# One loop over the middle quads, with the decision under a condition, and another way through the setup

## The edit

In `quads` the outer and the inner loop become one loop of 56 iterations over the middle quads, each with one body. Whether a quad decides is a condition on the loop's counter, taken on VectorE around the decision; on ScalarE the wait for the edges stands in every quad of the loop. In the setup the input `in_rows` and the power over 64 columns on GpSimd are gone; the scale, which stands one per partition, is spread over 32 columns, turned in 32 x 32 blocks and copied into rows by VectorE (19 linked instructions become 27). ScalarE issues the constants' DMAs, SyncE begins with x, and ScalarE waits for the setup ahead of its first instruction on the attention mask instead of ahead of everything.

```diff
 class Quad:
-    def __init__(self, o, rep, image=None):
-        self.o, self.rep, self.image = o, rep, image
+    def __init__(self, o, rep, image=None, before=None, within=None):
+        self.o, self.rep, self.image, self.within = o, rep, image, within
+        self.before = image - 1 if before is None and image is not None else before
...
-        with eng.Fori(2, images) as n:
-            body(Quad(n * QUADS, 2 * QUADS))
-            body(Quad(n * QUADS + 1, 2 * QUADS + 1, n))
-            with eng.Fori(2, QUADS) as q:
-                body(Quad(n * QUADS + q, 2 * QUADS + 2))
+        with eng.Fori(2 * QUADS, total) as q:
+            body(Quad(q, 2 * QUADS, (q - 1) // QUADS, (q - QUADS - 1) // QUADS, q % QUADS == 1))
...
         @block.sync
-            for dst, src in ((w_rest, w1t), (w2, w2r), (params, par)):
-                sp.dma_start(dst[:, :], src).then_inc(consts_in, 16)
-            sp.dma_start(rows[:, :, :].rearrange("p n k -> p (n k)"), rows_in).then_inc(consts_in, 16)
...
         @block.gpsimd
-            pool.wait_ge(setup_dve, 4)
+            pool.wait_ge(setup_dve, 2)
             nc.gpsimd.tensor_tensor(norm[:, 2:4], norm[:, 0:2], norm[:, 6:8], ALU.pow).then_inc(setup_pool, 1)
-            nc.gpsimd.tensor_tensor(rows[:, 1, :], rows[:, 1, :], half[:, :], ALU.pow).then_inc(setup_pool, 1)
...
         @block.scalar
+            for dst, src in ((w_rest, w1t), (w2, w2r), (params, par)):
+                act.dma_start(dst[:, :], src).then_inc(consts_in, 16)
+            act.dma_start(keys[:, :, :].rearrange("p r k -> p (r k)"), keys_in).then_inc(consts_in, 16)
+            act.dma_start(sel[:, :, :].rearrange("p u k -> p (u k)"), sel_in).then_inc(consts_in, 16)
+            act.dma_start(gather32[:, 0:SLOTS * TROWS], gather_in).then_inc(consts_in, 16)
...
+                        if not oc.at_least(j, L_HALVES, 1):
+                            act.wait_ge(setup_dve, SETUP)
                         if oc.image is not None and j == L_HALVES % STEPS:
                             act.wait_ge(s_edge, oc.image * (P // R))
...
-            act.wait_ge(setup_dve, SETUP)
             quads(act, images, body)
...
         @block.vector
-            dve.wait_ge(consts_in, 16 * 7)
+            dve.wait_ge(consts_in, 16 * 6)
             link(V.tensor_scalar(norm[:, 0:2], both[:, 4, :], BN_EPS, None, ALU.add))
             link(V.memset(norm[:, 6:8], -0.5))
-            link(V.memset(half[:, :], -0.5))
-            link(V.tensor_scalar(rows[:, 1, :], rows[:, 1, :], BN_EPS, None, ALU.add))
-            dve.wait_ge(setup_pool, 2)
-            link(V.tensor_tensor(rows[:, 0, :], rows[:, 0, :], rows[:, 1, :], ALU.mult))
-            link(V.tensor_tensor(w_rest[:, :], w_rest[:, :], rows[:, 0, :], ALU.mult))
+            link(V.memset(spread[:, 0, :], 0.0))
+            dve.wait_ge(setup_pool, 1)
             link(V.tensor_tensor(norm[:, 4:6], both[:, 1, :], norm[:, 2:4], ALU.mult))
+            link(V.tensor_scalar(spread[:, 0, :], spread[:, 0, :], norm[:, 4:5], None, ALU.add))
+            link(V.transpose(spread[:, 1, :], spread[:, 0, :]))
+            for q in range(P // R):
+                for n in range(2):
+                    link(V.tensor_copy(rows[R * q:R * (q + 1), R * n:R * (n + 1)], spread[R * n:R * (n + 1), 1, :]))
+            link(V.tensor_tensor(w_rest[:, :], w_rest[:, :], rows[:, :], ALU.mult))
...
                     if decide and j == 1:
-                        dve.wait_ge(s_sums, oc.image * DUETS)
-                        for a, unit in ((0, 64.0), (1, 256.0 * 1024.0)):
...
+                        if oc.within is None:
+                            decision()
+                        else:
+                            with dve.If(oc.within):
+                                decision()
...
                         if oc.rep > QUADS + 1:
-                            dve.wait_ge(s_halves, oc.image * ITEMS - ITEMS)
+                            dve.wait_ge(s_halves, oc.before * ITEMS)
```

More of the change, by code:

```diff
@@ L115, in pairs, with build @@
     body(Pair(end + many + 3, end + many + 3))
-def build(nc, x, w1t, w2r, par, keys_in, sel_in, gather_in, rows_in, out, bin_scale):
+def build(nc, x, w1t, w2r, par, keys_in, sel_in, gather_in, out, bin_scale):
     fp32, bf16, fp16 = mybir.dt.float32, mybir.dt.bfloat16, mybir.dt.float16
@@ L161, in build @@
         w_rest = sb("w_rest", [P, C], fp32)
-        half = sb("half", [P, C], fp32)
-        rows = sb("rows", [P, 2, C], fp32)
+        spread = sb("spread", [P, 2, R], fp32)
+        rows = sb("rows", [P, C], fp32)
         w_part = [sb(f"w_part{i}", [P, C], bf16) for i in range(3)]
@@ L193, in build @@
         block = ctx.enter_context(nc.Block())
-        SETUP = 19
+        SETUP = 27
         BIG, SMALL = 0, 1
@@ L213, in _ @@
         def _(sp):
-            for dst, src in ((w_rest, w1t), (w2, w2r), (params, par)):
-                sp.dma_start(dst[:, :], src).then_inc(consts_in, 16)
-            sp.dma_start(rows[:, :, :].rearrange("p n k -> p (n k)"), rows_in).then_inc(consts_in, 16)
-            sp.dma_start(keys[:, :, :].rearrange("p r k -> p (r k)"), keys_in).then_inc(consts_in, 16)
-            sp.dma_start(sel[:, :, :].rearrange("p u k -> p (u k)"), sel_in).then_inc(consts_in, 16)
-            sp.dma_start(gather32[:, 0:SLOTS * TROWS], gather_in).then_inc(consts_in, 16)
             def store(oc, j, lag, s):
@@ L413, in attention, with decision @@
                         V.tensor_scalar(a[:, :], a[:, :].bitcast(u16), 1.0, None, ALU.is_gt).then_inc(s_att, 1)
+                    def decision():
+                        dve.wait_ge(s_sums, oc.image * DUETS)
+                        for a, unit in ((0, 64.0), (1, 256.0 * 1024.0)):
+                            V.scalar_tensor_tensor(
+                                out=by_part(sums, a), in0=by_part(sums, a), scalar=unit, in1=by_part(keys, a),
+                                op0=ALU.mult, op1=ALU.add).then_inc(s_key, 1)
+                        dve.wait_ge(s_key, oc.image * 2)
+                        V.tensor_reduce(best[0:TROWS, :], sums[0:TROWS, :, :], axis=AX.X, op=ALU.max).then_inc(s_best, 1)
+                        dve.wait_ge(s_best, oc.image)
+                        V.transpose(turned[:, :], best[:, :]).then_inc(s_turned, 1)
+                        dve.wait_ge(s_turned, oc.image)
+                        V.tensor_reduce(kmax[:, :], turned[:, :].rearrange("r (s m) -> r s m", s=SLOTS),
+                                        axis=AX.X, op=ALU.max).then_inc(s_kmax, 1)
+                        dve.wait_ge(s_kmax, oc.image)
+                        V.tensor_scalar(kbin[:, :], kmax[:, :], 255, 255, ALU.bitwise_and, ALU.bitwise_xor)\
+                            .then_inc(s_kbin, 1)
+                        dve.wait_ge(s_kbin, oc.image)
+                        if oc.rep > QUADS + 1:
+                            dve.wait_ge(s_halves, oc.before * ITEMS)
+                        for q in range(P // R):
+                            V.tensor_scalar(edge[R * q:R * (q + 1), :], kbin[:, q % 2:q % 2 + 1], -2.0, -0.5,
+                                            ALU.mult, ALU.add).then_inc(s_edge, 1)
                     def high_words(first, end):
@@ L436, in body @@
                     if decide and j == 1:
-                        dve.wait_ge(s_sums, oc.image * DUETS)
-                        for a, unit in ((0, 64.0), (1, 256.0 * 1024.0)):
[L439 to L453, removed]
-                            dve.wait_ge(s_halves, oc.image * ITEMS - ITEMS)
-                        for q in range(P // R):
-                            V.tensor_scalar(edge[R * q:R * (q + 1), :], kbin[:, q % 2:q % 2 + 1], -2.0, -0.5,
-                                            ALU.mult, ALU.add).then_inc(s_edge, 1)
+                        if oc.within is None:
[3 more added lines that the diff above has]
+                                decision()
                     if prep:
@@ L633 @@
         par[:, 5 + k] = vec[name][0]
-    rows = np.tile(np.concatenate([vec["bn1_gamma"], vec["bn1_var"]])[None].astype(np.float32), (P, 1))
     keys, sel, gather = constants()
     arrays = {"in_x": np.ascontiguousarray(x).reshape(images * C, PIX), "in_w1t": w1t, "in_w2": w2r, "in_par": par,
-              "in_keys": keys, "in_sel": sel, "in_gather": gather, "in_rows": rows}
+              "in_keys": keys, "in_sel": sel, "in_gather": gather}
     nc = bacc.Bacc("TRN2", target_bir_lowering=False, num_devices=1)
```

## What the kernel has to compute

```python
def _histc_argmax(x):                      # x: 16 x 64 x 256 x 256, fp32
    flat = x.reshape(B * C, H * W)
    in_range = (flat >= 0.0) & (flat <= 255.0)
    idx = jnp.clip((flat * (256 / 255.0)).astype(jnp.int32), 0, 255)
    hist = zeros((B * C, 256)).at[rows, idx].add(in_range)
    return hist.argmax(axis=-1).reshape(B, C)

def _bn(a, gamma, beta, mean, var):
    inv = gamma * jax.lax.rsqrt(var + 1e-5)
    return a * inv + (beta - mean * inv)

dominant = _histc_argmax(x)
att = (floor(x).astype(int32) != dominant[:, :, None, None]).astype(x.dtype)
a = relu(_bn(einsum('bchw,oc->bohw', att, conv1_w) + conv1_b, *bn1))   # 64 -> 64
a = sigmoid(_bn(einsum('bchw,oc->bohw', a, conv2_w) + conv2_b, *bn2))  # 64 -> 1
return x * a
```

## The kernel as it stood

| | before |
|---|---|
| time, median of 3 runs | 3485.88 us (3484.55 to 3487.24) |
| profiled execution | 3485.17 us, span 3483.3 us |
| TensorE matmul busy | 3085.5 us (89%) |
| VectorE busy | 3305.9 us (95%) |
| ScalarE busy | 3229.8 us (93%) |
| GpSimd busy | 11.4 us (0%) |
| chain that ended last | VectorE 68%, issue 19%, TensorE 7% |
| HBM | 537.43 MB read, 268.44 MB written, 231 GB/s over the span |

### Its profile

One profiled execution on the slowest core, in us unless ns is written; L12 is line 12 of the kernel. 1 busy time (PEld: TensorE's weight loads), 2 busy tenths in 40 slices (PEclk: granted clock), 3 DMA queues, 4 the chain that ended last, 5 costly groups with the idle time before them and its releaser, 6 DMA issues.

```text
span 3483.3 us, 185878 instructions
## 1 busy us (share of the span) xinstructions
PE 3085.5 (89%) x80896; PEld 2408.3 (69%) x80896; DVE 3305.9 (95%) x5171; ACT 3229.8 (93%) x2818; POOL 11.4 (0%) x6
## 2 busy tenths in 40 slices
PE   4889899998999999899999999999899999999965
PEld 4867777776777777677777777777677777777731
DVE  7989999999999999999999999999999999999943
ACT  5679999999999999999999999999999999999976
POOL 1000000000000000000000000000000000000000
PEclk9999999999999999999999999999999999999987
DMA  3368888888888888888888888888888888888888
GB/s 117 109 170 232 241 240 247 239 245 235 248 247 232 249 231 250 238 239 242 241 246 235 249 245 232 250 233 249 239 244 244 236 246 229 252 244 234 223 223 228
DMA packets 259228, 807.59 MB, mean 232 GB/s; under 512 B 29296, under 2 KB 29552, under 8 KB 226288
## 3 DMA queue, kind: packets, MB, share of 16 engines
q1 hardware_dynamic: 259056, 805.98, 80.5%
HBM read 537.43 MB, written 268.44 MB: 231 GB/s over the span
## 4 chain that ended last, share of the span: by engine, by line
DVE 68%; issue 19%; PE 7%; DMA 3%; ACT 1%; SPq 1%; DVEq 1%; POOL 0%; ACTq 0%; POOLq 0%
DVE onehot_h L390 26%; DVE onehot_l L390 14%; DVE x L408 11%; DVE low L462 4%; DVE quanta L464 4%; DVE high L475 4%; PE counts L517 4%; DMA out_y<-x 2%; DVE att L413 2%; PE pre L556 1%; PE logit L571 1%; DVE parts L492 1%; ACT gate L278 1%; DVE sums L434 0%; SPq L237 0%
## 5 line engine op out<-in xcount | busy, mean ns | idle before, releaser
L517 PEld LDWEIGHTS counts<-onehot_l,onehot_h 128*128 128x128 fp8e5 x65536 | 1952.9, 98 | 226.9 <-issue 220.3
L517 PE MATMUL counts<-onehot_l,onehot_h 128*128 128x64 fp8e5 x65536 | 2013.6, 193 | 56.9 <-DVE onehot_l L390 45.9
L390 DVE TENSOR_SCALAR onehot_h<-high 128x2048 uint16<-128x2048 uint16 x2048 | 1288.4, 677 | 23.1 <-issue 16.8
L556 PE MATMUL pre<-att,w_part 64*64 64x512 bf16 x6144 | 454.7, 399 | 318.0 <-DVE att L413 266.9
L408 DVE TENSOR_TENSOR x<-x,gate 128x1024 f32<-128x1024 f32 x512 | 619.2, 1209 | 89.2 <-ACT gate L278 89.2
L390 DVE TENSOR_SCALAR onehot_l<-low 128x2048 uint16<-128x2048 uint16 x1024 | 653.5, 677 | 0.0
L286 ACT ACTIVATE hidden<-pre,norm 128x1024 f32<-128x1024 f32 x512 | 581.9, 1136 | 64.9 <-PE pre L556 63.8
L278 ACT ACTIVATE gate<-logit,norm 128x1024 f32<-128x1024 f32 x512 | 581.9, 1137 | 17.7 <-PE logit L571 16.4
L571 PE MATMUL logit<-hidden,w 64*64 64x512 f32 x4096 | 565.4, 621 | 3.9 <-issue 2.4
L296 ACT ACTIVATE att<-x,edge 128x2048 int16<-128x2048 f32 x256 | 516.4, 2017 | 21.1 <-DMA x<-in_x 17.9
L314 ACT ACTIVATE quanta<-x 128x2048 int16<-128x2048 f32 x256 | 496.3, 1938 | 11.9 <-DVE edge L379 10.1
(11 more groups left out here) (35 smaller groups left out, 332.7 us busy)
## 6 DMA issues: line engine op xcount, KB each, us to landing
x<-in_x SPq DMA_DIRECT2D x256, 1024.0 KB, 5.5
x<-in_x SPq DMA_DIRECT2D x512, 512.0 KB, 6.4
out_y<-x SPq DMA_DIRECT2D x1024, 256.0 KB, 3.9
keys<-in_keys SPq DMA_DIRECT2D x1, 256.0 KB, 2.8
sel<-in_sel SPq DMA_DIRECT2D x1, 128.0 KB, 2.6
rows<-in_rows SPq DMA_DIRECT2D x1, 64.0 KB, 2.1
w_rest<-in_w1t SPq DMA_DIRECT2D x1, 32.0 KB, 1.9
w<-in_w SPq DMA_DIRECT2D x1, 32.0 KB, 1.9
```

Source lines behind the costliest of these rows:

```text
L390: return V.tensor_scalar(dst, src.rearrange("p (t u) -> p t u", u=U), abs(by), mask, op, ALU.bitwise_and)
L517: last = T.matmul(counts[h][:, WN * g:WN * (g + 1)], oh[:, WM * at:WM * (at + 1)], ol[:, WN * at:WN * (at + 1)], start=t % PACK == 0, stop ...
L556: last = T.matmul(pre[C * k:C * (k + 1), 512 * side:512 * (side + 1)], w_part[n][rows, :], att[b][rows, SUB * s + 512 * k:SUB * s + 512 * ...
```

## Expected

The prediction took VectorE, busy 95% of the span, to bound the kernel wherever it matters. From 3485.88 us it subtracted 9 us for the head and 16.8 us for the loop's seams, giving 3460 us, range 3450 to 3500.

## Timing with the edit

Change in run time: -0.43%.

The changed kernel takes 3470.14 us (median of 6 runs, 3467.48 to 3472.95) against 3485.22 us for the kernel before in the same runs: 15.1 us less, ratio 0.9957 with a 95% interval of 0.9944 to 0.997. The profiled execution took 3469.73 us, its span is 3467.9 us. The forecast was 3460 us, 9 and 16.8 us less.

What follows compares the result with a forecast made beforehand.

Steps and rivals of the forecast that it cites:

- the head: Kernel start, before VectorE's first instruction on data at 24.20 us: VectorE was to start about 9 us earlier.
- the seams: Between two images, where VectorE stands 1.32 us with no releaser but issue: 13 times in the middle, 16.8 us to go.
- VectorE bounds the kernel, so what leaves its path reaches the end: Whole kernel: VectorE, busy 95% of the span, bounds it wherever it matters; head and loop savings lie on its path.
- the 24 linked instructions: VectorE's setup chain behind the small power: 0.23 us per link, 5.6 us in all.
- The constants: Setup inputs, there at 6.7 us before; now sharing the DMA with the first loads of x, 1 us added.
- The 1.3 us of idle time at each image's seam is the jump back over three bodies, and a loop of one body has none: Image seams: 1.32 us of VectorE idling read as the long jump; one body's jump should be free, like the inner loop's.
- The skip over the decision and its register operations hide: In the one loop: the skip and its few register operations should hide as the inner jump does, adding no time.
- All 16.8 us reach the end: Middle image seams: the whole 16.8 us of VectorE's issue waits was subtracted from the kernel's time.
- The forecast's way to a slower kernel: Loop: 1.32 us at each of 56 jumps, 74 us, 3534 us; skip stall alone (42 times), about 3515 us; slower 0.23.

Runs made afterwards that it cites:

- one filler: The changed kernel with one more VectorE instruction (a reduction of keys into a spare tile) at each image's seam: 3468.7 us, ratio 0.9951.

## Afterwards

### Why the kernel got faster, and why by 15 us and not 26

The forecast said 3460 us: 9 us less from the head, in which the setup keeps VectorE from its first data, and 16.8 us less from the seams, where the loop goes from one image to the next. The measured time was 3470.14 us, against 3485.22 us for the kernel before. The direction and both sources were right; what they are worth, 15.1 us, was not, as most of the loop's share went into another wait. Nothing in the sum stood for that wait; that 3470 us lies between the forecast's 3450 and 3500 us is owed to the width of this range.

**VectorE bounds the kernel, so what leaves its path reaches the end: right for the head.** With the new setup alone, and the old loops, the kernel took 3477.0 us against 3485.77 us. VectorE began on data at 17.10 us instead of 24.20 us.

**The head gives 9 us: mis-sized, it measured 7.1 us.** The 10.55 us power on GpSimd is gone, the 24 linked instructions took 5.2 us (5.6 us forecast), and ScalarE was ready in time as forecast. The constants were the miss: 1 us was allowed for their sharing of the DMA with x, and they came 3.9 us later (VectorE's first instruction at 10.65 us instead of 6.72 us). The last of them took 6.8 us from issue to landing instead of 3.1 us; that x beside them makes this is likely, but no run took the two apart.

**The 1.3 us of idle time at each image's seam is the jump back over three bodies, and a loop of one body has none: the idle time went as forecast.** In the changed kernel no wait for issue remains on VectorE, where 13 of them had taken 16.8 us, and the body with the decision in it still jumps for free. With the old nested loops put back, and the new setup kept, 16.9 us were there again. That it is the length of the jump, and not something else at the end of the outer loop, no run tells apart. The Trainium skill says in "Runtime: NRT & Kernel Launch", section "Instruction fetch mechanics", that a taken branch stalls when its target is not in the engine's current two-page window of instructions. The trace agrees in kind: 0.94 to 1.43 us at the long jump back, and nothing that shows at the short one.

**The skip over the decision and its register operations hide: nearly.** The skip costs nothing that shows. Ahead of the writes of edge VectorE now waits 0.18 us in each of 14 decisions, 2.5 us.

**All 16.8 us reach the end: this is the step that failed.** With the one loop alone, and the old setup, the kernel took 3478.61 us, 7.2 us less. The main cause is TensorE's clock. Behind each decision TensorE waits 3.9 us for the attention mask, and near the end of this wait, or just behind it, its clock falls to the lower level, 1.2 GHz. In the kernel before it stayed there for 3.4 us behind twelve of fourteen decisions, and VectorE then waited 0.57 to 0.70 us for ScalarE's gate, one step later. In the changed kernel it stayed there for 6.8 us behind twelve of fourteen, slowed the next 128 matmuls of the histogram too (5.15 us, where they take 3.91 us at the full clock), and VectorE waited 1.8 us. From 400 to 3200 us the gate waits rose from 12.5 to 23.0 us, which is 10.5 of the 16.8 us; the new waits ahead of edge are another 2.5 us. What shows it is a run with four matmuls that nothing reads, 3.2 us an image, in TensorE's idle time behind the decision. The changed kernel then took 3443.13 us, its gate waits in that stretch were gone and the clock stood at 1.00, all of its speed; the kernel before with the same matmuls took 3473.72 us. So the whole change is worth 30.6 us between these medians when the clock is held up behind the decisions, and 15.1 us when it isn't. Between the two traces it is 26.2 us, as the stretch between the first two decisions happened to take 5.7 us longer in the changed one; over eight traces that stretch took 212.5 to 218.2 us.

**It isn't the code of the new loop.** With one more VectorE instruction at each seam, 8.4 us of work in all, the changed kernel took 3468.7 us, no more than without; the gate waits shrank from 23.0 to 12.2 us. With three, 25 us of work, it took 3487.91 us. A wait that gives way to added work is no fixed cost of the condition or the decision. What decides its length is how long the slow stretch lasts, and this changes with the timing of the images.

**Why the slow stretch is longer in the changed kernel: it goes by where in the image the clock falls, and that goes by the image's length.** Over 84 decisions of six kernels (the two of the change and four variants of them) the clock stayed low for 6.8 us where it fell 8.7 to 9.7 us behind the decision (wait for the gate 1.35 to 1.82 us), and for 3.4 us where it fell 9.9 to 12.0 us behind it (0.39 to 0.70 us). The falls keep a distance of their own: 208.21 us from decision to decision in 12 of 13 cases in the kernel before, whose images took 207.97 to 209.46 us. So an image shorter than 208.21 us meets the next fall later, and a longer one earlier. In the kernel before, an image with the short wait takes mostly 208.2 to 208.6 us, and the fall moves forward by 0.4 us or less each time; only twice, each time behind an image of 209.2 us, did it come as early as 9.3 us behind the decision, with a wait of 1.64 us. In the changed kernel an image takes 206.3 us without such a wait (as in the run with the four matmuls), 207.0 us with the short one and 208.2 us with the long one, and with the long one it meets every fall at the same place. It did so eleven times in a row, each time with the wait of 1.8 us. With the old setup and the one loop the images crept up to the same length, from 207.81 over 208.09 to 208.20 us, as the wait grew from 1.40 over 1.68 to 1.80 us; one filler scattered them to between 206.9 and 208.6 us. What sets the 208.21 us, and why a fall lasts 3.4 us at one place and 6.8 us at another, no run here tells. The Trainium skill says in "TensorE: Matmul & The Clock Gate", section "Part 1: The HAM clock gate", that TensorE's activity is watched in a window that is free-running and doesn't start anew with a kernel. The traces agree in that the falls kept their distance where the images did not; no run here shows that window itself.

The forecast's way to a slower kernel, a stall at each of the 56 jumps or at the skip, did not come. Of the span's 15.4 us, 1.8 us are from the tail behind the last decision, 147.34 and 145.53 us. It took 144.4 to 147.3 us over eight traces of kernels that all end in the same way, so it is taken for scatter.

### What to carry to other kernels

When time is taken from the engine that bounds a kernel, look for the waits that follow a long idle time of TensorE in the same period: 3.9 us of idle time cost 0 to 1.8 us of the bounding engine's time here, by the timing of the whole loop and not by the work in it. Where it recurs, a few matmuls that nothing reads can be worth more than the change itself (25 to 27 us against 15 us). And idle time of 1.3 us with the releaser issue, once in each iteration of an outer loop over several long bodies, went away here with one loop over a single body with a condition.

### What the runs showed that was not expected

- One VectorE instruction more in each of 14 images cost nothing: 3468.7 us against 3470.14 us.
- Small constants issued beside the first 1 MB loads reached VectorE at 10.65 us instead of 6.72 us.
- A gap that the profile ended with "issue" on VectorE cost more than its length: with TensorE fed in both kernels, the loop without its 16.9 us took 24.6 us less in the middle, as 4.8 us of gate waits behind the gaps and 2.7 us of VectorE's busy time went too.
- The falls of TensorE's clock stayed 208.21 us apart in the kernel before, while its images took 207.97 to 209.46 us.
